# Delta rule: sums of squares in two column halves of the array, values turned by transposes, another order of calls

## What was changed

The sums of squares of both halves of q (and of k) are taken in one call, `sums`, by sixteen matmuls of 128 tokens; those of the first half write partitions 0 to 63 of `N2`, those of the second half partitions 64 to 127, from 64 columns of ones each. ScalarE takes one Ln for both halves and four Exps, two for each half, on 64 partitions each, that spread the roots over all 128 partitions. The values of a chunk are turned by a transpose with the identity in place of the matmul by the negated one; to keep the signs, `kb_t` and the tile `aq` are negated where they are copied, and `rms` is negated once. The count of semaphore steps of the norms changes with it, and the calls in the bodies of TensorE, ScalarE, VectorE and GpSimd stand in another order.

```diff
-                    pe.matmul(N2[:], ones[:], sq[:, i, :], start=True, stop=True).then_inc(m["qn_ps"], 1)
+                def sums(done):
+                    for c in range(HC):
+                        for i in range(NH):
+                            mm = pe.matmul(N2[i * 64:(i + 1) * 64, chunk(c)], ones[:, 0:64], sq[:, i, chunk(c)], start=True, stop=True)
+                    mm.then_inc(done, 1)
+                def norm_q(f, x):
+                    if x:
+                        pe.wait_ge(m["on_ln"], x.upto(2, 2))
+                    else:
+                        pe.wait_ge(m["k_ln"], f.upto(1, 0))
+                    pe.wait_ge(m["q_sq"], f.upto(2, 2))
+                    alone(pe)
+                    sums(m["qn_ps"])
+                def norm_k(f):
+                    pe.wait_ge(m["q_ln"], f.upto(1, 1))
+                    pe.wait_ge(m["k_sq"], f.upto(2, 2))
+                    alone(pe)
+                    sums(m["kn_ps"])
...
-                    mm = pe.matmul(X2[:, 0:P], v[:, r.p, chunk(c)], neg_i[:], start=True, stop=(c == 0))
+                    mm = pe.transpose(X2[:, 0:P], v[:, r.p, chunk(c)], ident[:])
                     if c:
-                        mm = pe.matmul(X2[:, 0:P], kq[:, r.p, 0, chunk(c)], st[:, c % 2, :], start=False, stop=True)
+                        mm = pe.matmul(X2[:, 0:P], kq[:, r.p, 0, chunk(c)], st[:, c % 2, :], start=False, stop=True, skip_group_check=True)
...
+                def spread_root(t, ln, rs):
+                    act.activation(rn[:, 1, :], N2[:], ACT.Ln, bias=eps[:, 0:1]).then_inc(ln, 1)
+                    act.wait_ge(ln, t.upto(1, 1))
+                    for n, (dst, i, src) in enumerate(((0, 0, 0), (64, 0, 0), (0, 1, 64), (64, 1, 64))):
+                        if n > 1:
+                            act.wait_ge(rs, t.upto(4, n))
+                        act.activation(rn[dst:dst + 64, i, :], rn[src:src + 64, 1, :], ACT.Exp, scale=-0.5).then_inc(rs, 1)
...
-                    act.activation(kb_t[:, half(i)], PB[i][:], ACT.Copy).then_inc(m["kbt_set"], 1)
+                    act.activation(kb_t[:, half(i)], PB[i][:], ACT.Copy, scale=-1.0).then_inc(m["kbt_set"], 1)
...
-                    dve.wait_ge(m[rs], f.upto(2, i + 1))
+                    dve.wait_ge(m[rs], f.upto(4, 2 * (i + 1)))
...
                     if l:
                         project_v(f, l, first, 0)
                         diagonal(l)
+                    if r:
+                        solve(r, 0)
+                    if l:
                         project_v(f, l, first, 1)
-                    if r:
-                        solve(r, 0)
+                        level(l, 0)
                     if x:
                         norm_o(None, x, None, 1)
+                    if r:
+                        outputs(r, 0)
                     if f:
                         project_q(f, l, 0)
-                    if l:
-                        level(l, 0)
-                    if r:
-                        outputs(r, 0)
-                    if f:
                         project_q(f, l, 1)
                     if r:
                         residual(r, 1)
+                    if l:
+                        level(l, 1)
+                    if r:
+                        solve(r, 1)
+                    if f:
+                        norm_q(f, x)
...
```

More of the change, by code:

```diff
@@ L40 @@
 MC_CONST = 10 + 1 + 1 + 2 + 6
-KC_CONST = 5 * 7 + 8 + 1 + 5 + 1 + 3
+KC_CONST = 5 * 7 + 8 + 5 + 1 + 3
 E_N, E_G, E_K, E_H, E_CAP = 32, 8, 4, 128, 128
@@ L1663, in body @@
                         product(l, 3)
+                        product(l, 4)
                         left(l, 0)
-                        product(l, 4)
+                        left(l, 1)
                         v_add(l, 1)
-                        left(l, 1)
+                        left(l, 2)
                         v_add(l, 2)
-                        left(l, 2)
                         v_add(l, 3)
+                        left(l, 3)
                         product(l, 5)
-                        left(l, 3)
                     if f:
@@ L1806, in norm_o @@
                     elif f:
-                        pe.wait_ge(m["k_ln"], f.upto(2, 2))
+                        pe.wait_ge(m["k_ln"], f.upto(1, 1))
                     elif x:
@@ L1996, in body @@
                     if f:
+                        project_q(f, l, 0)
                         project_q(f, l, 1)
@@ L2011, in body @@
                         lower(l, 1)
+                        level(l, 2)
+                    if x:
+                        project_out(x, 1, 0)
                     if r:
@@ L2014, in body @@
                     if f:
-                        norm_q(f, x, 1)
-                    if x:
-                        project_out(x, 1, 1)
+                        project_f(f, 0)
+                    if l:
+                        update(l, 1)
                     if r:
@@ L2020, in body @@
                     if l:
-                        level(l, 2)
-                    if f:
-                        project_f(f, 0)
+                        level(l, 3)
                     if r:
                         outputs(r, 2)
-                    if l:
-                        update(l, 1)
+                    if x:
+                        project_out(x, 1, 1)
                     if f:
@@ L2037, in body @@
                         lower(l, 2)
-                        level(l, 3)
                     if r:
                         outputs(r, 3)
+                    if f:
+                        project_k(f, 1)
                     if l:
                         update(l, 2)
-                    if f:
-                        project_k(f, 1)
                     if r:
@@ L2048, in body @@
                         level(l, 4)
-                        lower(l, 3)
                     if r:
                         solve(r, 4)
+                    if l:
+                        lower(l, 3)
                     if f:
-                        norm_k(f, 0)
+                        norm_k(f)
                     if l:
@@ L2057, in body @@
                         outputs(r, 4)
-                    if f:
-                        norm_k(f, 1)
+                    if l:
+                        lower(l, 4)
+                        level5(l)
+                        update(l, 4)
                     if r:
                         residual(r, 5)
+                        norm_o(f, r, x, 0)
+                        solve(r, 5)
                     if l:
-                        level5(l)
-                        lower(l, 4)
-                    if r:
[L2066 to L2069, removed]
+                        lower5(l)
                         project_g(f, l, 0)
@@ L2073, in body @@
                     if l:
-                        lower5(l)
+                        update5(l)
+                        project_g(f, l, 1)
                     if r:
@@ L2086, in body @@
                     if l:
-                        update5(l)
+                        level6(l, 1)
                     if r:
                         residual(r, 7)
-                    if l:
-                        level6(l, 1)
                     if first:
                         low_rank_g(f, l)
+                    if l:
+                        lower6(l)
+                    if r:
+                        solve(r, 7)
+                    if l:
+                        turn_kb(f, l, first, 0)
+                        turn_kb(f, l, first, 1)
                     if r:
                         project_out(r, 0, 1)
[L2096 to L2100, removed]
                     if f:
@@ L2104, in body @@
                         update6(l)
+                    if f:
+                        spread_beta(f, l, first, 1)
                     if r:
                         outputs(r, 7)
-                    if f:
-                        spread_beta(f, l, first, 1)
                 turns(pe, body)
@@ L2195, in root_q @@
+                def root_q(f, x):
+                    act.wait_ge(m["qn_ps"], f.upto(1, 1))
                     act.wait_ge(m["k_raw"], f.upto(2, 0))
                     if x:
[L2197 to L2207, removed]
+                        act.wait_ge(m["og"], x.upto(2, 2))
+                    spread_root(f, m["q_ln"], m["q_rn"])
@@ L2209, in root_o, with root_k @@
+                def root_k(f):
+                    act.wait_ge(m["kn_ps"], f.upto(1, 1))
+                    act.wait_ge(m["q_raw"], f.upto(2, 2))
+                    spread_root(f, m["k_ln"], m["k_rn"])
                 def root_o(f, r, i):
@@ L2333, in body @@
                         raw_v(l, 1)
+                        tap_v(l, 0)
                     if x:
@@ L2340, in body @@
                         square_q(f, x, 0)
+                        square_q(f, x, 1)
                     if r:
                         residual(r, 1)
-                    if f:
-                        square_q(f, x, 1)
                     if l:
@@ L2347, in body @@
```

(113 more changed lines are left out.)

64 lines of the change are left out of this document (14 added, 50 removed).

## What the kernel has to compute

```python
q = _l2norm(einsum(x, Wq)); k = _l2norm(einsum(x, Wk)); v = einsum(x, Wv)   # per head of 128
q, k, v = (_causal_dwconv_silu(t, conv_t) for t in (q, k, v))
beta = sigmoid(einsum(x, Wb)); g_forget = -exp(A_log) * softplus(g_lin + dt_bias)

def step(Sst, inp):                       # one token, state Sst is 128 x 128 per head
    qt, kt, vt, gt, bt = inp
    Sst = Sst * exp(gt)[..., :, None]
    err = vt - einsum('bhk,bhkv->bhv', kt, Sst)
    Sst = Sst + bt[..., None, None] * kt[..., :, None] * err[..., None, :]
    ot = einsum('bhk,bhkv->bhv', qt, Sst)
    return (Sst, ot)
# then a gated RMS norm of the outputs, times rms_scale, and the projection Wo, added to the residual
```

## The kernel as it stood

| | |
|---|---|
| median of 3 executions | 6168.15 us (6167.98 to 6175.29) |
| profiled execution | 6174.54 us, span 6172.8 us |
| TensorE matmul busy | 5095.3 us, 83% |
| TensorE weight load busy | 3164.8 us, 51% |
| VectorE busy | 4282.0 us, 69% |
| ScalarE busy | 3580.2 us, 58% |
| GpSimd busy | 3455.2 us, 56% |
| mean granted TensorE clock | 0.914 of full speed |

### One profiled run, no edit

The page is one execution under the profiler, slowest core; times in us unless marked ns, Lnnn a source line. Parts: engine busy times, 40 slices in busy tenths (PEclk is TensorE's granted clock), DMA queues, the critical chain, the costliest instruction groups (busy, mean ns, idle before and its releaser), DMA issues. The chain is left out here.

```text
span 6172.8 us, 226252 instructions
## 1 busy us (share of the span) xinstructions
PE 5095.3 (83%) x93045; PEld 3164.8 (51%) x93069; DVE 4282.0 (69%) x5477; ACT 3580.2 (58%) x5722; POOL 3455.2 (56%) x2696
## 2 busy tenths in 40 slices
PE   4785888887488999989888889888888998988780
PEld 1332444444155656556555556655555665556560
DVE  5565767665377777778777877877777787877340
ACT  3564555555366666667666666666666666666220
POOL 2346666565365656556665656656665666656143
PEclk6897888888799999999999999999999999999795
DMA  1000000000100000000000000000000000000132
GB/s 48 1 1 12 13 12 14 12 14 6 54 15 13 15 12 15 18 12 15 13 15 12 13 22 12 15 13 15 11 13 22 12 15 12 13 14 7 67 111 30
DMA packets 129822, 116.64 MB, mean 19 GB/s; under 512 B 15216, under 2 KB 122128, under 8 KB 127760
## 3 DMA queue, kind: packets, MB, share of 16 engines
q1 hardware_dynamic: 122640, 92.64, 4.8%
q0 software_dynamic: 6144, 8.92, 0.8%
HBM read 83.92 MB, written 17.60 MB: 16 GB/s over the span
## 5 line engine op out<-in xcount | busy, mean ns | idle before, releaser
L1621 POOL TENSOR_TENSOR kda_kb<-kda_kb,kda_pr 128x512 f32<-128x512 f32 x384 | 478.0, 1245 | 702.1 <-PE kda_bank L1849 482.9
L2568 DVE TENSOR_TENSOR kda_kq<-kda_kq,kda_pr 128x1024 f32<-128x1024 f32 x384 | 655.3, 1707 | 1.7 <-PE kda_bank L1849 0.7
L1633 POOL TENSOR_TENSOR kda_kraw<-kda_kraw,kda_tq 128x1024 f32<-128x1024 f32 x192 | 575.6, 2998 | 54.3 <-ACT kda_tq L2169 54.0
L1627 POOL TENSOR_TENSOR kda_v<-kda_v,kda_tq 128x1024 f32<-128x1024 f32 x192 | 513.7, 2675 | 112.4 <-ACT kda_tq L2154 112.4
L673 POOL TENSOR_TENSOR ssm_wg<-ssm_wg,ssm_gm 128x512 f32<-128x512 f32 x256 | 350.9, 1391 | 305.9 <-ACT ssm_wg L1068 305.6
L1948 PE MATMUL kda_bank<-kda_neg_i,kda_v 128*128 128x128 f32 x1024 | 234.9, 313 | 245.7 <-DVE kda_st L2598 160.3
L2320 ACT ACTIVATE kda_rr<-kda_bank 128x128 f32<-128x128 f32 x512 | 140.7, 275 | 428.9 <-PE kda_bank L1950 427.3
L1948 PEld LDWEIGHTS kda_bank<-kda_neg_i,kda_v 128*128 128x128 f32 x1024 | 178.2, 197 | 408.0 <-issue 305.2
L2586 DVE COPY kda_uu<-kda_bank 128x128 f32<-128x128 f32 x512 | 144.3, 282 | 259.1 <-PE kda_bank L1959 257.5
L1849 PEld LDWEIGHTS kda_bank<-kda_kq,kda_kb 128*32 128x32 f32 x20480 | 214.2, 111 | 173.6 <-issue 153.9
L1819 PE MATMUL kda_bank<-kda_gate,kda_w_o 128*128 128x512 f32 x512 | 296.3, 663 | 4.5 <-DVE kda_gate L2609 3.7
(11 more groups left out here) (428 smaller groups left out, 15250.8 us busy)
## 6 DMA issues: line engine op xcount, KB each, us to landing
kda_w_qk<-in_k_wq SPq DMA_DIRECT2D x64, 128.0 KB, 2.3
kda_w_qk<-in_k_wk SPq DMA_DIRECT2D x64, 128.0 KB, 2.2
kda_w_v<-in_k_wv SPq DMA_DIRECT2D x64, 128.0 KB, 2.1
kda_w_o<-in_k_wo SPq DMA_DIRECT2D x64, 128.0 KB, 2.1
ssm_w_in<-in_m_win SPq DMA_DIRECT2D x32, 192.0 KB, 2.7
kda_xnb<-normed SPq DMA_DIRECT2D x5, 1024.0 KB, 5.3
net_res<-in_x SPq DMA_DIRECT2D x1, 4096.0 KB, 12.6
normed<-first_xn SPq DMA_DIRECT2D x1, 4096.0 KB, 11.3
```

The lines of the kernel that those rows point to most:

```text
L1621: pool.tensor_tensor(side, side, prods(l, k)[:, :, 1:2].broadcast_to([P, n, hh]), ALU.mult).then_inc(m["kbs"], 1)
L1627: pool.tensor_tensor(v[:, l.p, :], v[:, l.p, :], tq[:, (i - 1) % 2, :], ALU.add).then_inc(m["v_add"], 1)
L1633: pool.tensor_tensor(kraw[:, 1, :], kraw[:, 1, :], tq[:, (i - 1) % 2, :], ALU.add).then_inc(m["q_add"], 1)
L2568: dve.tensor_tensor(side, side, prods(l, k)[:, :, 0:1].unsqueeze(1).broadcast_to([P, 2, n, hh]), ALU.mult).then_inc(m["sc"], 1)
```

## Forecast, written ahead of the run

TensorE was taken to set the pace, busy 900 of 1000 us. Savings of 1.9 and 0.9 us a turn made 179 us in 64 turns; nine tenths, 160 us, gave 6010 us, 8 times in 10 between 5920 and 6120.

## On the chip

New time over old: 0.9659, so faster.

The kernel takes 5959.76 us (5947.73 to 5969.47) against 6168.06 us before (6166.63 to 6175.29): a ratio of 0.9659, 95% interval 0.9640 to 0.9678, or 208 us less. The profiled execution took 5958.4 us with a span of 5956.7 us.

What follows compares the result with a forecast made beforehand.

Steps and rivals of the forecast that it cites:

- work that was to give 160 us: Merged sums and transposes on TensorE in the delta rule: nine tenths of 179 us saved, taken as 160 us.
- the new order can gain or lose more than that ... I leave it at zero: Order of calls: could gain or lose more, as TensorE idles 100 of 1000 us; counted as zero.
- a wait that the prediction had named in passing: TensorE's wait for the carried state, 1.61 us, given as an example of its idle time.
- The 60.6 us that the prediction took for a turn: Delta rule: one turn, from one output projection to the same one of the next head; 64 turns.
- together 2.8 us a turn, 179 us: TensorE: 1.9 us from sums and 0.9 us from transposes saved a turn, 179 us in 64 turns.
- the 58 us of 0.9 us in 64 turns: Transposes on TensorE: 0.14 us each against 0.25 for a matmul, eight values a turn, saving 0.9 us.
- the 122 us that were counted for them: Merged sums on TensorE: about 1.09 us in place of 2.04, twice a turn, saving 1.9 us a turn.
- what the change adds on ScalarE: Roots for q and k: each one Ln less and two Exps more, 1.15 us a turn on an engine often idle.
- The rival, that both halves wait for the longer chain of Ln and Exps on ScalarE: Norms: 3.2 us chain, TensorE stands 4 us more a turn, about 6245 us; slower by over 0.2%: 0.14.

## Afterwards

### Why the prediction held in its number and not in its reasons

The prediction said 6010 us, between 5920 and 6120, and faster; 5959.76 us lies in that range. Its account of the gain was wrong in two of its steps and left out a cost, and these errors covered each other: work that was to give 160 us gave 7, an order that was put at nothing gave 268, and a sign that was not counted took 68. That the number was hit is luck.

**The step "the new order can gain or lose more than that ... I leave it at zero".** This is the step that failed. The main cause of the measured gain is the new order of calls: put alone into the kernel before, with the old matmuls and the old norms, it took the time from 6166 to 5899 us, 268 us less, more than the 208 us of the whole change. It takes away a wait that the prediction had named in passing: TensorE's residual waited for the state carried by VectorE, 41.5 us in 1000 before and none with the new order alone (158 and 1.5 us over the whole delta rule, 1600 to 5700 us). TensorE's idle time was (1000 - 899.85) us in 1000 at a mean turn of 63.5 us, 6.4 us; with the new order alone it is (1000 - 940.42) in 1000 at 59.1 us, 3.5 us. That is 2.8 us a turn, an estimate of some 180 us in all from the share of this one stretch. The other 88 us or so go with shorter busy time: the 4 us behind a wait ran at a granted clock of 0.64, and the output projection's matmuls fell from 666 to 606 ns a record. This division, and the clock's part in it, is read from rows and was not isolated by a run. The 60.6 us that the prediction took for a turn was one short turn; it does not enter its sum.

**The step "together 2.8 us a turn, 179 us", of which nine tenths were taken.** The prices were right: the merged sums took 1.09 us for an expected 1.09, and the matmul after a transpose started 0.11 us after it, where behind the old matmul it was 0.22 us. What failed is that this work was taken to lie on the path. With the new order, and with no sign on GpSimd, transposes and sums together took the kernel from 5899 to 5892 us, within the uncertainty: the transposes alone made it 38 us slower and the sums 45 us faster. TensorE's busy time did fall, and its idle time rose in its place, to 89 us in 1000 from 60; 27 of these 30 us stand inside the runs of small matmuls for the inverse (16.3 and 23.8 us in place of 3.2 and 10.4), and the profile gives no releaser for them. In the old order the transposes alone, with the sign off GpSimd, did give 48 us, close to the 58 us of 0.9 us in 64 turns. The merged sums gave 37 us there (6387 to 6350 us, both with the sign on GpSimd), so in either order little more than a third of the 122 us that were counted for them. A saving in one order is not carried over to another by its price.

**A cost that the prediction left out: the sign on GpSimd.** The prediction counted what the change adds on ScalarE, and did not mention the four multiplications by minus one in each turn that replaced copies on GpSimd (1352 ns for 791). These stand right ahead of the scaling of `kb`, the tile of scaled keys that TensorE transposes at the end of a turn. With the transposes alone in the old order they made the kernel 6387 us; with the sign left to ScalarE's copy of the residual, which had it for nothing, 6127 us. In the changed kernel the same move gives 68 us: 5892 against 5960 us. It should have been a term of the sum, though the prediction had GpSimd at only 607 us busy in 1000.

**The rival, that both halves wait for the longer chain of Ln and Exps on ScalarE, 4 us more of TensorE's time in each turn.** It did not occur. The one long wait for the scaled q and k, at the projection for the decay, came once in 1000 us (11.3 us) and is there with the old norms too (10.6 us).

In sum, in ratios, with the parts put in one after the other: new order -4.4%, transposes +0.6%, merged sums -0.7%, sign on GpSimd +1.1%, together -3.4%, which is the measured change. In another sequence the parts would come out otherwise, as the transposes show.

What stays open is what holds TensorE once the waits for the other engines are gone. Its idle time without a releaser grew whenever work was taken off TensorE in the new order (126 us in 3000 with the new order alone, 185 with the transposes, 216 with the sums as well), with most of the growth inside runs of small matmuls, and it did so too when each half's sums were one matmul (229 us). It grew in the old order as well (111 to 145 us with the transposes and the sign off GpSimd), where they still paid. No run here shows its cause.

### What to carry to other kernels

In a software pipeline with in-order queues, price a reorder as you price an operation: find the calls that stand between a producer and its consumer in each of the two queues, because here the new order as a whole was worth 268 us while the removed work was worth 7 us in it, within the uncertainty. When a sign or a scale has to move, look for an instruction that carries it for nothing already, and see who waits behind the one that you lengthen, however idle its engine looks. A prediction that hits its number still has to be taken apart: one part's gain covered another part's loss here.

### What the runs showed of the hardware

- A multiplication by a constant on GpSimd took 1352 ns where a copy of the same 32x256 elements took 791 ns (658 ns in the kernel with the new order alone). By the distance between starts, which does not rest on GpSimd's rough spans, four of them took 6.15 us for 3.67 us.
- A wait of 2.35 us was followed by about 14 us at the lower clock level (0.51 and 0.52 granted in two neighbouring stretches, with a second idle time of 1.63 us at the end of the first), in which the four records of a value projection took 3.74 us, where such a group takes 1.88 us at the upper level. After 1.61 us of idle time the granted clock was 0.64 over the next 4 us.
- At the first call of the loop body TensorE stands idle for up to 4.7 us in some turns, in all versions (19.7 us in 1000 before, 22.3 with the new order alone), with no releaser in the profile. From 2991 to 3498 us of the kernel before it stands there every 125 to 127 us, which is once in two turns, and the loop holds two turns. The Trainium skill, "Runtime: NRT & Kernel Launch", section "Instruction fetch mechanics", says that a taken branch to instructions outside the prefetched window has to fetch them first; the trace has its idle time at that place, and no run here shows that this is the reason.
- Activations over 64 partitions cost as much as over 128 (629 and 631 ns for 512 elements each).
